# Filler matmuls at the ends of two attention loops and inside a last matmul stage

## The chip, the cores and the metric

The kernel runs on one core of one Trainium2 chip. The metric is the device time of one execution in microseconds (us). TensorE (PE in the rows) does the matmuls, PEld is its loading of weights, DVE is VectorE, ACT is ScalarE, POOL is GpSimd, SP is the engine that here only issues transfers. The span of a profile runs from the first to the last instruction.

## The reference

The input is one 64x64 map of 32 channels. Two triangle multiplications, two triangle attentions (4 heads over 64 keys, once along rows and once along columns), a two-layer transition, and then an involution: a 5x5 kernel worked out per position from the map itself and applied to it.

```python
z = z + tm(z, 0, True)
z = z + tm(z, 1, False)
z = z + ta(z, 0)
zt = jnp.swapaxes(z, 1, 2)
zt = zt + ta(zt, 1)
z = jnp.swapaxes(zt, 1, 2)
x = _ln(z, pt_ln_w, pt_ln_b)
z = z + (jax.nn.relu(x @ pt_1_w + pt_1_b) @ pt_2_w + pt_2_b)
# involution, on the z of above as x
z = jax.nn.relu(gamma * (jnp.einsum('bhwc,cd->bhwd', x, w1) + b1 - mean) / jnp.sqrt(var + BN_EPS) + beta)
kern = jnp.einsum('bhwd,dk->bhwk', z, w2) + b2
out = jnp.einsum('bhwpg,bhwpng->bhwng', kern, patches)
```

## The kernel before, in words

Everything is float32 and stays in SBUF. Each engine has one program written out by hand, and its order is the order in the code; an engine waits only on semaphores (`wait_ge`). Nothing reorders: what stands ahead of a wait on TensorE runs before that wait, what stands behind it runs after.

**Attention** (`attention`, called for `ta0` and `ta1`). The map is cut into 16 tiles (`TILES`), and a loop of 22 turns runs them through a pipeline with lags. In turn t TensorE does, in this order: the four transposes of the probabilities of tile t-3 (L1164); the subtraction of the maximum from the scores of tile t, for t below 16 (L1169); the 16 products of probabilities and values of tile t-4, into small 64x32 pieces (L1187); new scores in even turns up to 12 (L1108, L1114); and in turns 9, 13, 17 and 21 the output projection of a quarter of the map (L1151). Around it ACT does the exponentials (L635) and copies the transposed probabilities out (L641), POOL scales them (L475), DVE sums (L851), ACT and DVE/POOL take the products out and gate them (L647, L487, L860), and DVE adds the residual (L812). Turns 16 to 21 are the end of the loop: no new tile comes in, and the chain of a tile (transpose, copy, product, gating, projection) runs out. In turn 21 the last projection waits for the gating of tile 15. Behind it comes the layer norm of the next stage, first its centring of two halves (L923), which reads the residual's result, and then its variance (L934) with a few filler matmuls (L915).

**Fillers.** `keep_warm(b, n)` issues n matmuls of 128x128 by 256 columns into PSUM bank b, whose result nobody reads. The kernel has 22 such calls on the constant `cst` and three at the start. A float32 matmul leaves two records in the trace, so n calls are 2n records of L915.

**Involution.** After the transition the map goes into a padded buffer `xpad`, from there to memory (`xhop`) and back as shifted copies `xs` in eight transfers. There are 25 units (`UNITS`). Units 0 to 4 (kind B) read `xpad`, units 5 to 24 (kind A) read `xs` and so wait for those transfers. For each unit TensorE makes the kernel weights of both halves (L1266, L1268: float32r matmuls), DVE multiplies 17 of them with the map (L901), ACT and POOL the other 8 (L681, L509; `ON_POOL`), and TensorE sums the products into banks 0 and 1 (`accumulate`: L1248 for kind B, L1250 for kind A). `ACC_AFTER` says after which unit's weights which sums are made. The weights of unit u wait until the product of unit u-3 has left its banks, so those of unit 9 wait for the product of unit 6, the first of DVE that needs `xs`.

Of the kernel before, what the change touches and what calls it, by code (L numbers as in the profile page):

```python
# [61 lines left out]
def build_program(nc, z_rows, z_cols, vecs, consts, selrow, tm_w, tm_rows, ta_w, ta_qk, pt_w, inv_w1, inv_w2, out):  # L62
    with ExitStack() as ctx:
        def sb(name, cols, dt=F32, parts=128):
            return ctx.enter_context(nc.sbuf_tensor(name, [parts, cols], dt))
# [22 lines left out]
        def sig(name):  # L88

            name = shared(name)[0]  # L90
            if name not in signals:
                signals[name] = ctx.enter_context(nc.semaphore(name))
            return signals[name]

        def at(name, count):

            return shared(name)[1] + count

        psum = ctx.enter_context(nc.psum_tensor("psum", [128, 8 * HALF], F32))
        bank = [psum[:, i * HALF:(i + 1) * HALF] for i in range(8)]  # L100
# [5 lines left out]
        cst = sb("cst", 128 * len(CONST))  # L106
# [9 lines left out]
        def K(name):  # L116
            i = CONST.index(name)
            return cst[:, 128 * i:128 * i + 128]
# [10 lines left out]
        folded = sb("folded", 3)  # L129
        w2s = sb("w2s", 2 * KS * 128, F32R)  # L130
        stackid = sb("stackid", C)
        b2shift = sb("b2shift", KS)


# [68 lines left out]
        def half(buf, ch):  # L203
            return buf[:, ch * HALF:(ch + 1) * HALF]
# [30 lines left out]
        TILES = 16  # L235
# [3 lines left out]
        def tile_of(t):  # L239
            return t // GB, t % GB  # L240
# [7 lines left out]
        def value_block(m, g, i2):  # L248

            return ((m // 2) * GB + g) * HALF + ((m % 2) * 2 + i2) * 128  # L250
# [69 lines left out]
        def kern_banks(i):  # L320
            return psum[:, (2 + 2 * (i % 3)) * HALF:(4 + 2 * (i % 3)) * HALF]
# [3 lines left out]

        WARM_START, WARM_LN, WARM_WEIGHTS = 3, 5, 2
        WARM_TRIANGLE, WARM_KERNEL = 2, 4


        LN = {  # L330
# [358 lines left out]
        def _(dve):  # L689
# [14 lines left out]
                                            ALU.mult, ALU.add).then_inc(sig(f"{name}_x"), 1)  # L704

            nc.vector.memset(sq[0][:, 0:256], 0.0).then_inc(sig("blank"), 1)

            dve.wait_ge(sig("in_vec"), at("in_vec", 16))
            nc.vector.tensor_scalar(halfgb[:, :], vec[:, VEC["tm0_gb"]:VEC["tm0_gb"] + 4], 0.5, None, ALU.mult).then_inc(sig("halfgb"), 1)
# [198 lines left out]
        def _(pe):  # L908
            mm = nc.tensor.matmul
# [154 lines left out]
            def attention(st, s, swap, ln_waits):  # L1064
# [40 lines left out]
                def scores(p):  # L1105

                    for t in (2 * p, 2 * p + 1):
                        mm(bank[t % 4], pairr[:, :], bst[:, :], start=True, stop=False, skip_group_check=True)  # L1108
                    for a in range(2):
                        for i2 in range(2):  # L1110
                            for t in (2 * p, 2 * p + 1):
                                m, g = tile_of(t)
                                r = 4 * m + 2 * i2 + a
                                last = mm(bank[t % 4][64 * i2:64 * i2 + 64, :].rearrange("p (h a k) -> p h a k", h=H, a=2)[:, :, a, :],  # L1114
                                          x[C * g:C * g + C, r * N:(r + 1) * N],
                                          Y[C * g:C * g + C, :].rearrange("p (h f) -> p h f", h=H)[:, :, r * N:(r + 1) * N],
                                          start=False, stop=False, skip_group_check=True)
                                if a == 1 and i2 == 1:
                                    last.then_inc(sig(f"{st}_scores"), 1)
# [35 lines left out]
                for t in range(TILES + LAG_OUT):  # L1155
                    if LAG_T <= t < TILES + LAG_T:
                        u = t - LAG_T
                        if u == 0:
                            pe.wait_ge(sig(f"{st}_g_act"), at(f"{st}_g_act", 5))
                        else:  # L1160
                            pe.wait_ge(sig(f"{st}_PT"), at(f"{st}_PT", u))
                        pe.wait_ge(sig(f"{st}_probs"), at(f"{st}_probs", u + 1))
                        for h in range(H):
                            last = nc.tensor.transpose(bank[T_BANK][:, 128 * h:128 * h + 128],  # L1164
                                                       PN[u % 2][:, 128 * h:128 * h + 128], K("ident"))
                        last.then_inc(sig(f"{st}_ptrans"), 1)
                    if t < TILES:
                        pe.wait_ge(sig(f"{st}_max"), at(f"{st}_max", t + 1))
                        mm(bank[t % 4].rearrange("p (a k) -> p a k", k=N), identr[:, :],  # L1169
                           mx[:, 8 * t:8 * t + 8].unsqueeze(2).broadcast_to([128, 8, N]),  # L1170
                           start=False, stop=True, skip_group_check=True).then_inc(sig(f"{st}_lowered"), 1)
                    if LAG_A <= t < TILES + LAG_A:
                        u = t - LAG_A
                        m, g = tile_of(u)
                        pe.wait_ge(sig(f"{st}_PT"), at(f"{st}_PT", u + 1))
                        if u == 0:
                            pe.wait_ge(sig(f"{st}_g_act"), at(f"{st}_g_act", 8))
                        else:
                            if u % 2:
                                pe.wait_ge(sig(f"{st}_avout"), at(f"{st}_avout", u // 2 + 1))  # L1180
                            else:
                                pe.wait_ge(sig(f"{st}_og_dve"), at(f"{st}_og_dve", u // 2))
                        for i2 in range(2):
                            v0 = value_block(m, g, i2)
                            for a in range(2):
                                for h in range(H):
                                    last = mm(bank[AV_BANK + a][C * h:C * h + C, 64 * i2:64 * i2 + 64],  # L1187
                                              vals[64 * a:64 * a + 64, v0 + C * h:v0 + C * h + C],
                                              PT[u % 2][64 * a:64 * a + 64, 128 * h + 64 * i2:128 * h + 64 * i2 + 64],
                                              start=True, stop=True, skip_group_check=True)  # L1190
                        last.then_inc(sig(f"{st}_av"), 1)
                    if t >= 2 and t % 2 == 0 and t + 3 < TILES:
                        pe.wait_ge(sig(f"{st}_exp"), at(f"{st}_exp", t))
                        scores(t // 2 + 1)
                    if t >= LAG_OUT and (t - LAG_OUT) % GB == GB - 1:
                        out_projection((t - LAG_OUT) // GB)

# [30 lines left out]
            pe.wait_ge(sig("w2_ready"), at("w2_ready", 1))  # L1228
            pe.wait_ge(sig("inv_zr"), 2)
            pe.wait_ge(sig("stackid"), at("stackid", 1))  # L1230

            def wait_product(u):

# [7 lines left out]
            def accumulate(n, ch):  # L1241

                for u in ACCUMULATE[n]:
                    wait_product(u)
                for u in ACCUMULATE[n]:
                    kind, i, g = UNITS[u]
                    if kind == "B":
                        last = mm(bank[ch], K("ident"), half(prod[u % NPROD], ch), start=n == 1, stop=False, skip_group_check=True)  # L1248
                    else:
                        last = mm(bank[ch][C * g:C * g + C, :], stackid[:, :], half(prod[u % NPROD], ch), start=False, stop=n == 8,  # L1250
                                  skip_group_check=True)
                if n == len(ACCUMULATE) - 1:
                    last.then_inc(sig("inv_done"), 1)
                elif ch == 1:
                    last.then_inc(sig("inv_acc"), 1)

            for u, (kind, i, g) in enumerate(UNITS):
                if u >= 3:
                    if u - 3 in ON_POOL:
                        pe.wait_ge(sig("inv_kbuf"), ON_POOL.index(u - 3) + 1)  # L1260
                    else:
                        pe.wait_ge(sig("inv_prod_dve"), ON_DVE.index(u - 3) + 1)
                for ch in range(2):
                    pe.wait_ge(sig("inv_zst"), ch + 1)
                    if kind == "B":
                        last = mm(half(kern_banks(u), ch), w2s[:, (KS + i) * 128:(KS + i + 1) * 128], half(zst, ch), start=True, stop=True)  # L1266
                    else:
                        last = mm(half(kern_banks(u), ch), w2s[C * g:C * g + C, i * 128:(i + 1) * 128], half(zst, ch)[C * g:C * g + C, :],  # L1268
                                  start=True, stop=True)
                last.then_inc(sig("inv_kern"), 1)  # L1270
                for n, ch in ACC_AFTER.get(u, ()):
                    accumulate(n, ch)


# [104 lines left out]
```

## Time and profile before

| what | value |
|---|---|
| time, median of 3 runs | 240.35 us |
| the three runs | 243.51, 238.16, 240.35 us |
| the profiled execution's own time | 243.51 us |
| its span | 241.6 us |
| mean granted TensorE clock | 0.977 |
| busy: PE, DVE, ACT, POOL | 90%, 57%, 54%, 38% |

The profiled execution is the slowest of the three. Between its span and its own time lie 1.9 us. A granted clock of 1.00 is TensorE at 2.4 GHz, 0.50 is 1.2 GHz; values between are means of a stretch that holds both.

### The profile page before, as it was taken

What the parts mean: (1) busy time and instruction counts of PE and PEld (TensorE: products, weight loads), DVE (VectorE), ACT (ScalarE), POOL (GpSimd) and SP (SyncE); (2) the same over time, 40 slices, a digit from 0 to 9 for tenths busy, and PEclk for the clock granted to TensorE, in tenths of its full rate; (3) what the DMA queues carried; (4) which work ended last, traced back from release to release, by engine and by line L of the source; (5) the groups of instructions that cost most, each with busy time, mean ns of one, the idle gap of its engine ahead of it and who ended that gap; (6) DMA issues with size and microseconds to landing.
All of it is one profiled execution on the core that took longest, in us unless ns stands there. A gap on an engine that the chain in (4) does not pass through costs nothing.

```text
span 241.6 us, 6516 instructions
## 1 busy us (share of the span) xinstructions
PE 217.4 (90%) x2766; PEld 113.8 (47%) x2766; DVE 138.4 (57%) x246; ACT 130.7 (54%) x218; POOL 92.7 (38%) x107
## 2 busy tenths in 40 slices
PE   7989999899999978999859999789997886899994
PEld 4557544675344435655534444355664341533231
DVE  0441655545884666877730457676885154848882
ACT  2857696485384655655633745665556372314230
POOL 6000006540211227765920003387477300159761
PEclk9999999999999999999986999999999799999999
DMA  6508302323032000000000010000000002780002
GB/s 217 193 5 224 155 0 86 94 87 90 1 133 73 3 0 3 3 4 3 3 4 0 11 24 0 0 3 4 3 3 5 0 0 88 202 174 0 0 3 87
DMA packets 7035, 12.01 MB, mean 50 GB/s; under 512 B 2080, under 2 KB 4000, under 8 KB 6848
## 3 DMA queue, kind: packets, MB, share of 16 engines
q1 hardware_dynamic: 6240, 10.90, 14.9%
q10 hardware_dynamic: 576, 0.70, 0.9%
q8 instruction: 22, 0.36, 0.6%
q14 instruction: 5, 0.04, 0.1%
q0 software_dynamic: 192, 0.00, 0.0%
HBM read 8.82 MB, written 2.79 MB: 48 GB/s over the span
## 4 chain that ended last, share of the span: by engine, by line
PE 66%; ACT 9%; DVE 9%; DMA 7%; issue 5%; POOL 3%; SPq 0%; DVEq 0%; POOLq 0%; ACTq 0%
PE psum L1114 7%; PE psum L1164 7%; PE psum L923 6%; PE psum L1081 6%; PE psum L934 5%; PE psum L1108 4%; PE psum L1250 4%; PE psum L1187 3%; PE psum L998 3%; PE psum L979 3%; PE psum L1268 3%; ACT soft L641 3%; DMA abv<-xhop 2%; DMA xhop<-soft 2%; PE psum L915 2%
## 5 line engine op out<-in xcount | busy, mean ns | idle before, releaser
L475 POOL TENSOR_TENSOR soft<-soft,rinv 128x512 f32<-128x512 f32 x32 | 33.3, 1042 | 24.8 <-DVE rinv L854 24.6
L641 ACT ACTIVATE soft<-psum 128x512 f32<-128x512 f32 x32 | 19.1, 598 | 26.2 <-PE psum L1164 26.2
L841 DVE TENSOR_REDUCE mx<-psum 128x8 fp32r<-128x512 f32 x32 | 21.6, 679 | 15.7 <-PE psum L1114 15.7
L1164 PE MATMUL psum<-cst,soft 128*128 128x128 f32 x128 | 20.9, 286 | 3.6 <-ACT soft L641 1.6
L851 DVE TENSOR_REDUCE rsum<-soft 128x8 f32<-128x512 f32 x32 | 21.5, 673 | 2.8 <-ACT soft L635 2.8
L635 ACT ACTIVATE soft<-psum 128x512 f32<-128x512 f32 x32 | 19.1, 596 | 6.0 <-PE psum L1169 6.0
L466 POOL TENSOR_SCALAR gth<-gth 128x512 f32<-128x512 f32 x16 | 9.5, 619 | 31.5 <-ACT gth L628 31.5
L1164 PEld LDWEIGHTS psum<-cst,soft 128*128 128x128 f32 x128 | 13.4, 140 | 13.2 <-ACT soft L641 8.5
L522 ACT ACTIVATE lnroom<-psum 128x512 f32<-128x512 f32 x14 | 8.4, 598 | 20.2 <-PE psum L923 20.2
L1114 PE MATMUL psum<-Y,x 32*64 32x256 f32 x256 | 17.5, 387 | 0.0
L1187 PE MATMUL psum<-soft,abv 64*32 64x64 f32 x1024 | 14.6, 222 | 2.2 <-ACT y L647 1.3
L1108 PE MATMUL psum<-bst,pairr 128*128 128x512 f32 x32 | 11.7, 447 | 3.8 <-ACT soft L635 2.6
L1081 PE MATMUL psum<-x,wyh 128*128 128x512 f32 x32 | 14.8, 606 | 0.0
L418 POOL COPY abv<-z1T 128x1024 f32<-128x1024 f32 x1 | 1.9, 1939 | 33.3 <-DVE z1T L792 33.3
L934 PE MATMUL psum<-lnroom,cst 128*128 128x512 f32 x28 | 14.6, 645 | 0.0
L1187 PEld LDWEIGHTS psum<-soft,abv 64*32 64x32 f32 x1024 | 9.8, 106 | 9.2 <-issue 7.6
L1169 PE MATMUL psum<-mx,identr 128*128 128x512 f32 x32 | 13.9, 453 | 0.0
L487 POOL TENSOR_TENSOR og<-gth,y 128x256 f32<-128x256 f32 x16 | 11.8, 737 | 2.9 <-ACT y L647 2.9
L1114 PEld LDWEIGHTS psum<-Y,x 32*64 32x64 f32 x256 | 8.2, 131 | 7.9 <-issue 5.8
L860 DVE TENSOR_TENSOR og<-gth,psum 128x256 f32<-128x256 f32 x16 | 7.7, 482 | 7.3 <-PE psum L1187 7.3
L825 DVE COPY Y<-psum 128x512 f32<-128x512 f32 x8 | 5.5, 692 | 10.2 <-PE psum L1081 10.2
L527 ACT ACTIVATE lnroom<-psum,vec 128x512 f32<-128x512 f32 x14 | 9.5, 679 | 3.1 <-PE psum L934 3.1
(180 smaller groups left out, 438.4 us busy)
## 6 DMA issues: line engine op xcount, KB each, us to landing
abv<-xhop SPq DMA_DIRECT2D x8, 272.0 KB, 4.7
gth<-inv_w SPq DMA_DIRECT2D x1, 1600.0 KB, 8.9
hop<-abv SPq DMA_DIRECT2D x2, 512.0 KB, 2.9
abv<-hop SPq DMA_DIRECT2D x8, 128.0 KB, 3.0
tmw<-tm_w SPq DMA_DIRECT2D x2, 384.0 KB, 4.3
z0R<-z_rows SPq DMA_DIRECT2D x2, 256.0 KB, 3.4
z0T<-z_cols SPq DMA_DIRECT2D x1, 512.0 KB, 6.0
hop<-gate SPq DMA_DIRECT2D x1, 512.0 KB, 2.6
```

The source lines that it names most:

```text
L475: pool.tensor_tensor(PN[u % 2][:, :].rearrange("p (a k) -> p a k", k=N), E_[u % NE][:, :].rearrange("p (a k) -> p a k", k=N), rinv[:, 8 * ...
L635: nc.scalar.activation(E_[t % NE], bank[t % 4], ACT.Exp).then_inc(sig(f"{st}_exp"), 1)
L641: nc.scalar.activation(PT[u % 2], bank[T_BANK], ACT.Copy).then_inc(sig(f"{st}_PT"), 1)
L841: nc.vector.tensor_reduce(mx[:, 8 * t:8 * t + 8], bank[t % 4].rearrange("p (a k) -> p a k", k=N), AX_X, ALU.max, negate=True).then_inc(sig ...
L851: nc.vector.tensor_reduce(rsum[:, 8 * u:8 * u + 8], E_[u % NE].rearrange("p (a k) -> p a k", k=N), AX_X, ALU.add).then_inc(sig(f"{st}_sum" ...
L923: mm(bank[cb[ch]], K("center"), half(src, ch), start=name not in LN_OF_SUM, stop=True, skip_group_check=True).then_inc(sig(f"{name}_center ...
L934: mm(bank[vb[ch]], K("mean"), half(sq[sset], ch), start=True, stop=True).then_inc(sig(f"{name}_var"), 1)
L1081: mm(bank[YBANKS[ch][h]], wyh[:, s * 512 + h * 128:s * 512 + (h + 1) * 128], half(x, ch), start=True, stop=True).then_inc(sig(f"{st}_yproj ...
L1108: mm(bank[t % 4], pairr[:, :], bst[:, :], start=True, stop=False, skip_group_check=True)
L1114: last = mm(bank[t % 4][64 * i2:64 * i2 + 64, :].rearrange("p (h a k) -> p h a k", h=H, a=2)[:, :, a, :], x[C * g:C * g + C, r * N:(r + 1) ...
L1164: last = nc.tensor.transpose(bank[T_BANK][:, 128 * h:128 * h + 128], PN[u % 2][:, 128 * h:128 * h + 128], K("ident"))
L1187: last = mm(bank[AV_BANK + a][C * h:C * h + C, 64 * i2:64 * i2 + 64], vals[64 * a:64 * a + 64, v0 + C * h:v0 + C * h + C], PT[u % 2][64 * ...
```

## The change

Two tables of numbers are added. `WARM_TAIL` puts `keep_warm(0, n)` behind the products of turns 16 to 20 of both attention loops, ahead of the output projection of the turn: 2, 2, 2, 3 and 4 calls, 13 a loop. The calls of turns 19 and 20 stand next to each other. `WARM_COPIES` puts 3 matmuls behind the weights and sums of unit 7 of the involution and 6 behind the weights of unit 8. These have the same shape (128x128 by 256 columns, float32) but take zeros as weights, from a new tile `nothing` that DVE clears at the start, and add to bank 0, so that the sums there do not change. TensorE waits once for `nothing`.

```diff
+        nothing = sb("nothing", 128)
...
+        WARM_TAIL = {TILES: 2, TILES + 1: 2, TILES + 2: 2, TILES + 3: 3, TILES + 4: 4}
+        WARM_COPIES = {7: 3, 8: 6}
...
             nc.vector.memset(sq[0][:, 0:256], 0.0).then_inc(sig("blank"), 1)
+            nc.vector.memset(nothing[:, :], 0.0).then_inc(sig("nothing"), 1)
...
                         scores(t // 2 + 1)
+                    if t in WARM_TAIL:
+                        keep_warm(0, WARM_TAIL[t])
                     if t >= LAG_OUT and (t - LAG_OUT) % GB == GB - 1:
                         out_projection((t - LAG_OUT) // GB)
...
             pe.wait_ge(sig("stackid"), at("stackid", 1))
+            pe.wait_ge(sig("nothing"), at("nothing", 1))
...
                 for n, ch in ACC_AFTER.get(u, ()):
                     accumulate(n, ch)
+                for _ in range(WARM_COPIES.get(u, 0)):
+                    mm(bank[0][:, 0:256], nothing[:, :], cst[:, 0:256], start=False, stop=False, skip_group_check=True)
```

TensorE at the end of the first attention loop, before: turns 16 to 21, and the layer norm's first lines. (`soft` holds the probabilities, `abv` the values, `og` the gated products, `cst` the constants.)

```order
L1164 MATMUL psum<-cst,soft 128x128 x4
L1187 MATMUL psum<-soft,abv 32x64 x16
L1164 MATMUL psum<-cst,soft 128x128 x4
L1187 MATMUL psum<-soft,abv 32x64 x16
L1151 MATMUL psum<-og,wohalf 32x256 x4
L1164 MATMUL psum<-cst,soft 128x128 x4
L1187 MATMUL psum<-soft,abv 32x64 x32
L1151 MATMUL psum<-og,wohalf 32x256 x4
L923 MATMUL psum<-z1R,cst 128x512 x2
```

The same place now; lines behind the change have moved by 4, so L919 is the filler, L1168 the transposes, L1191 the products, L1155 the projection and L927 the centring.

```order
L1168 MATMUL psum<-cst,soft 128x128 x4
L1191 MATMUL psum<-soft,abv 32x64 x16
L919 MATMUL psum<-cst 128x256 x2
L1168 MATMUL psum<-cst,soft 128x128 x4
L1191 MATMUL psum<-soft,abv 32x64 x16
L919 MATMUL psum<-cst 128x256 x2
L1155 MATMUL psum<-og,wohalf 32x256 x4
L1168 MATMUL psum<-cst,soft 128x128 x4
L1191 MATMUL psum<-soft,abv 32x64 x16
L919 MATMUL psum<-cst 128x256 x2
L1191 MATMUL psum<-soft,abv 32x64 x16
L919 MATMUL psum<-cst 128x256 x7
```

Four blocks came in: one behind each of the products of tiles 12, 13 and 14, and seven calls between the products of tile 15 and the last projection. The second loop has the same.

TensorE in the involution, before, from the sums behind unit 6 on: the weights of unit 7, a sum, the weights of units 8 and 9.

```order
L1268 MATMUL psum<-zst,w2s 128x512 x2
L1248 MATMUL psum<-gth,cst 128x512
L1268 MATMUL psum<-zst,w2s 128x512 x2
L1248 MATMUL psum<-lnroom,cst 128x512
L1268 MATMUL psum<-zst,w2s 128x512 x4
L1248 MATMUL psum<-gth,cst 128x512
```

The same place now (L1275 is the weights, L1255 the sum, L1281 the new matmuls):

```order
L1275 MATMUL psum<-zst,w2s 128x512 x2
L1255 MATMUL psum<-gth,cst 128x512
L1275 MATMUL psum<-zst,w2s 128x512 x2
L1255 MATMUL psum<-lnroom,cst 128x512
L1281 MATMUL psum<-cst,nothing 128x256 x3
L1275 MATMUL psum<-zst,w2s 128x512 x2
L1281 MATMUL psum<-cst,nothing 128x256 x6
L1275 MATMUL psum<-zst,w2s 128x512 x2
L1255 MATMUL psum<-gth,cst 128x512
```

The weights of unit 8 now stand behind three new matmuls, and those of unit 9 behind six more.

## Rows read from the trace of the kernel before

**Rows 1.** The page: busy time by engine, and the granted clock in 40 slices
```profile
PE 217.4 (90%) x2766; PEld 113.8 (47%) x2766; DVE 138.4 (57%) x246; ACT 130.7 (54%) x218; POOL 92.7 (38%) x107
...
PEclk9999999999999999999986999999999799999999
```

**Rows 2.** Stretches of 1 us at both loop ends: busy time, clock, DMA
```profile
123.00:124.00 1.00, 0.46 (x32) 0.33 (x32) 0.22 (x1) 0.99 (x1) 0.74 (x1) 1.00 0.03 8
124.00:125.00 1.00, 0.38 (x4) 0.23 (x8) 0.37 (x1) 0.30 (x1) 0.00 (x0) 0.83 0.08 16
125.00:126.00 1.00, 0.70 (x8) 0.00 (x0) 0.24 (x1) 0.00 (x0) 0.00 (x0) 0.50 0.00 0
...
131.00:132.00 1.00, 1.00 (x3) 0.29 (x3) 0.00 (x0) 0.26 (x1) 0.00 (x0) 0.76 0.00 0
...
189.00:190.00 1.00, 1.00 (x9) 0.44 (x3) 0.46 (x1) 0.00 (x0) 0.50 (x3) 0.76 0.00 0
...
192.00:193.00 1.00, 1.00 (x3) 0.37 (x2) 0.00 (x0) 0.07 (x1) 0.00 (x0) 0.54 0.00 0
```

**Rows 3.** The chain of waits, end of the first loop (start, us, what)
```profile
122.04 0.55 PE psum L1187 x28
...
123.14 0.55 PE psum L1187 x28
...
124.62 1.11 PE psum L1151 x8
...
126.30 3.78 PE psum L923 x4
130.08 2.48 PE psum L934 x4
132.56 2.16 PE psum L915 x10
```

**Rows 4.** The chain of waits, end of the second loop
```profile
184.93 0.38 PE psum L1187 x32
...
188.85 0.64 PE psum L1151 x8
189.49 3.61 PE psum L923 x4
193.10 1.81 PE psum L934 x4
```

**Rows 5.** The chain of waits: the same centring in an earlier layer norm
```profile
63.68 1.98 PE psum L923 x4
```

**Rows 6.** Instructions in order of time, TensorE at the end of the second loop
```profile
183.52 0.45 PE L1187 MATMUL psum<-soft,abv 64*32 64x64 f32 x32
...
184.28 0.66 PE L1164 MATMUL psum<-cst,soft 128*128 128x128 f32 x4 [0.30 <-ACT soft L641]
...
186.40 0.46 PE L1187 MATMUL psum<-soft,abv 64*32 64x64 f32 x32
...
187.53 0.46 PE L1187 MATMUL psum<-soft,abv 64*32 64x64 f32 x32 [0.67 <-ACT y L647]
```

**Rows 7.** Instructions in order of time, involution, units 7 to 9
```profile
216.22 1.12 PE L1248 MATMUL psum<-lnroom,cst 128*128 128x512 f32 x2
...
217.28 0.73 PE L1268 MATMUL psum<-zst,w2s 32*128 32x512 f32 x2
...
218.51 0.73 PE L1268 MATMUL psum<-zst,w2s 32*128 32x512 f32 x2 [0.50 <-DVE lnroom L901]
```

**Rows 8.** The chain of waits, involution
```profile
211.32 5.83 DMA abv<-xhop
...
219.24 1.05 PE psum L1248 x2
220.30 0.65 PE psum L1268 x3
...
234.86 3.61 PE psum L1250 x32
```

## Prediction, made before the result was known

> **What bounds the kernel now.** I read the page first. TensorE is busy 90% of the span, far ahead of any other engine, and its granted clock is full in all but three of forty slices [rows 1]. So two questions decide: where was the clock low, and is TensorE on the path where the new matmuls stand? The 1 us stretches answer the first. The clock is at 1.00 up to 124, falls inside 124 to 125, stays at 0.50 (1.2 GHz) and is back inside 131 to 132; at the second loop's end it falls inside 189 to 190 and is back inside 192 to 193 [rows 2]. Just ahead of the first fall TensorE was busy 0.46 of 1 us. These are the two places after which the change adds its 13 calls each. The page's three low slices of 6 us are these two places, two slices for the first and one for the second [rows 1]. In the involution every slice is at the top digit.
>
> The chain of waits answers the second question. At both loop ends it runs through TensorE's products, the gating on DVE, the last projection, the centring and the variance [rows 3, 4]. In the involution it comes out of the transfers that bring the shifted map (5.83 us, landing at 217.15), passes one product on DVE, and from 218.51 [rows 7] to 238.47 it is TensorE alone, fifteen pieces with no hole between them, of which the first after 218.51, the next and the last stand in [rows 8]. There TensorE is the bound, with DVE and POOL waiting for it now and then.
>
> **What the low clock costs, and so what can be won.** At the first end the projection takes 1.11 us in the chain against 0.64 at the second end, where the clock was still full; the centring 3.78 against 1.98 in an earlier layer norm; the variance 2.48 against 1.81 [rows 3, 4, 5]. That is 0.47 + 1.80 + 0.67 = 2.94 us. At the second end only the centring suffered: 3.61 - 1.98 = 1.63 us [rows 4, 5]. Together 4.6 us. From the profiled execution's 243.51 us this leaves 238.9 us, close to the fastest of the three runs, 238.16 us. So the spread of the runs is plausibly this clock, and 238.2 is the best that fillers costing nothing could reach: 0.9% under the median.
>
> The Trainium skill prices it otherwise. Its page "TensorE: Matmul & The Clock Gate" (Terms) takes the penalty as throttled time times one less the clock ratio. Reading the stretches of [rows 2] as throttled time, 6.8 us and 3.4 us, gives an estimate of 5.1 us in place of 4.6, and a final sum of 248.7 instead of 249.2. I keep the chain's 4.6, since some of the throttled time lies beside waits.
>
> **The price of one filler.** Five existing calls stand in the chain with 2.16 us at full clock [rows 3], so one costs 0.43 us of TensorE. The new ones have the same shape and type; that nine of them hold zeros I count as no difference.
>
> **The loop ends.** What counts is how long TensorE stands still at each block. The 16 products of a tile occupy it 0.38 us from their start to the start of what follows at once [rows 4]. I take the second end, with starts from [rows 6]. Turn 16: the products start at 183.52, are through at 183.90, the next transposes start at 184.28; 0.38 us are free, two calls take 0.86, so 0.48 is added. Turn 17: the projection followed at once, as the products' 0.38 us in the chain say, so all 0.86 is added; behind it everything of tiles 14 and 15 moves along, since TensorE's transposes set them off. Turn 18: from 186.78 (186.40 + 0.38) to 187.53 are 0.75 us free, 0.11 is added. Turns 19 and 20: from 187.91 to 188.85, where the projection had to wait for the gating, are 0.94 us free, and seven calls take 3.02: 2.08 added. Sum 3.53 us. At the first end turns 16 and 17 look alike (0.48 + 0.86); turn 18 has 122.42 to 123.14, 0.72 free, 0.14 added; the last has 123.52 to 124.62, 1.10 free, 1.92 added [rows 3]. Sum 3.40 us. All of it lands on the path, since the projection, the residual and the centring follow one another.
>
> Bounds for one end: if all that stands in turns 16 to 18 found cover, only the last block would count, 1.9 to 2.1 us; if none of the waits gave cover, 13 calls, 5.6 us. I take the step-by-step sums, which rest on the starts.
>
> **The involution.** The three calls behind unit 7 stand in front of the weights of unit 8, which in the trace start at 217.28, right behind the sum that began at 216.22 [rows 7]: no free time, 1.30 us added, start at 218.58. Then unit 8's weights stream 0.44 us (two parts of 0.22, from the pieces of L1268 and the transition behind them [rows 8]: 0.65 to the next sum, of which I read 0.21 as the change from float32r to float32). Then that change, 0.22, six calls of 0.43, 2.59, and the change back, 0.19 (a sum of one half takes 1.05 in the chain where two parts of 0.43 stream [rows 8]). Unit 9's weights then start at 222.02 instead of 218.51: 3.5 us later. The only cover is what TensorE stood idle between units 8 and 9, waiting for the product of unit 6. If the two changes of type cost nothing it is 3.1 us; if no cover is used it is 4.3. Nothing behind it takes this back: from unit 9 to the end TensorE is the chain, so a later start is a later end. The clock was full here, so these nine calls win nothing in this execution.
>
> The other additions: DVE's clearing of `nothing` stands at the start, ahead of a wait for a transfer, and costs nothing; the wait for it on TensorE comes 200 us later; nothing is queued behind it that could start sooner.
>
> **Sum.** 243.51 + 3.40 + 3.53 + 3.5 - 4.6 = 249.3 us against the profiled execution; from the fastest run, which I take to have had the full clock, 238.16 + 10.4 = 248.6 us. I forecast 249.0 us, 3.6% over the median of 240.35. A difference of under 2% counts as none.
>
> **Rivals.** First, not slower: the nine matmuls of the involution cost nothing because the shifted map lands late. It is one mechanism: they fill TensorE's wait ahead of unit 9 in full if the landing comes some 3.5 us later than 217.15. Then the time is 238.16 + 6.9 = 245.1 us, just inside 2%. For it speaks that a transfer's time can differ between executions; against it, that the landing would have to be that late in runs that end at 238.16 as well, where there is no room for it.
>
> Second, the fillers do not do what they are for: the clock falls nevertheless in the loop ends, since the transposes and small products between them stay as sparse as they were. Then the savings of 4.6 are gone and the last seven calls run at half clock, 3.0 us more each end where the fall comes before them: 249.3 + 4.6 + 3.0 = 256.9 us with one such end. Against it: seven full-array matmuls stand directly ahead of the projection, and existing blocks of that kind (132.56, five calls) run at full clock [rows 3].
>
> Third, more cover than I see in turns 16 to 18, where POOL and ACT and not TensorE may be last: 1.4 us less at each end, 246.3 us.
>
> Fourth, faster by over 2%, under 235.5 us: the low clock would have to cost more in the timed runs than in the slowest of them, which is the profiled one. I see no row for that.
>
> **How the numbers follow.** Forecast (247 to 252 us): 0.63. Third rival (245.2 to 247): 0.13. First rival and lesser mixtures within 2%: 0.18. Faster: 0.03. Second: 0.03, counted as slower. The range of 244.0 to 252.0 leaves out the second rival (0.03), faster (0.03) and what of the same lies under 244 (0.12), 0.18 in all, and holds the bounds of the involution (3.1 to 4.3). Faster 0.03, same 0.18, slower 0.79.
>
> **What would show it.** In the changed kernel's profile: the clock at 1.00 through both loop ends and the centring back at 1.98 us in the chain; seven filler calls of 3.0 us in the chain between the last products and the projection; the distance from the last products' start to the projection's start some 3.4 us instead of 1.3 to 1.5; the weights of unit 9 starting some 4.9 us behind the landing of the shifted map instead of 1.4. I am wrong if TensorE's queue reaches unit 8 well ahead of the landing, or if the clock's dips in the timed runs of the kernel before are costlier than in this trace.

## The result, and the profile after

The changed kernel takes 252.04 us in the median (249.62 to 253.21, four runs) against 240.42 us for the kernel before: 1.050 times as long, 95% interval 1.0375 to 1.0635. Forecast were 249.0 us and a range up to 252.0. The direction and most of the size were right, the number was 3 us short and the result lies just outside the range. The profiled execution took 250.86 us with a span of 248.9 us.

The page of the changed kernel, with the clock in 40 slices under the busy time:

```profile
PE 229.2 (92%) x2836; PEld 124.8 (50%) x2836; DVE 138.8 (56%) x247; ACT 130.5 (52%) x218; POOL 92.8 (37%) x107
...
PEclk9999999999999999999999999999999999999999
```

The three low slices of [rows 1] are gone. All nine executions on record of the changed kernel have a mean clock of 0.993 or more; of the 50 of the kernel before that ran beside the experiments only 11 have. So the fillers as a whole hold the clock. That those at the loop ends do it there is not shown by this: the kernel `copies_only` below has none there, and its profile shows no fall at the loop ends either. To see what the fillers cost, two more rows of the kernel before are needed, the transposes of tile 13 at both loop ends (instructions in order of time, TensorE):

```profile
118.28 0.63 PE L1164 MATMUL psum<-cst,soft 128*128 128x128 f32 x4 [0.70 <-POOL soft L475]
```
```profile
182.96 0.52 PE L1164 MATMUL psum<-cst,soft 128*128 128x128 f32 x3 [0.66 <-POOL soft L475]
```

The same places of the changed kernel, in its chain of waits (start, us, what), the second loop's end and the layer norm behind it:

```profile
184.28 0.63 PE psum L1168 x4
184.91 0.39 PE psum L1191 x32
185.29 1.06 PE psum L919 x4
186.36 0.44 PE psum L1168 x4
186.79 0.38 PE psum L1191 x32
187.18 1.06 PE psum L919 x4
188.24 0.57 PE psum L1155 x8
188.81 0.59 PE psum L1168 x4
189.39 0.38 PE psum L1191 x32
189.78 1.06 PE psum L919 x4
190.84 0.38 PE psum L1191 x32
191.22 3.22 PE psum L919 x14
194.44 0.57 PE psum L1155 x8
195.01 1.91 PE psum L927 x4
196.92 1.81 PE psum L938 x4
```

The chain is now TensorE alone from the transposes to the projection, no wait between. Its centring takes 1.91 us against the 3.61 of [rows 4]. But a block of two calls takes 1.06 us and one of seven 3.22: 0.43 a call and 0.20 more for each block. The first end has the same pieces, with 1.98 us for the centring.

The involution of the changed kernel, chain of waits:

```profile
220.09 1.05 PE psum L1255 x2
221.15 1.29 PE psum L1281 x6
222.44 0.66 PE psum L1275 x2
223.10 2.79 PE psum L1281 x12
225.89 0.66 PE psum L1275 x2
...
242.17 3.61 PE psum L1257 x32
245.78 0.02 issue
245.81 0.60 ACT Y L686
```

Landmark by landmark (starts of the instructions in order of time; the projection there starts at 128.84 and 194.37, the sum at unit 7 at 220.02, unit 9's weights at 225.82):

| stretch | before | after | difference | forecast |
|---|---|---|---|---|
| start to tile 13's transposes, first loop | 118.28 | 118.75 | +0.47 | 0 |
| to the last projection | 6.34 | 10.09 | +3.75 | +3.40 |
| to tile 13's transposes, second loop | 58.34 | 55.44 | -2.90 | -2.94 |
| to the last projection | 5.89 | 10.09 | +4.20 | +3.53 |
| to the sum at unit 7 | 27.37 | 25.65 | -1.72 | -1.63 |
| to unit 9's weights | 2.29 | 5.80 | +3.51 | +3.5 |
| to ACT's copy of the result | 19.98 | 19.99 | 0 | 0 |

The sum is 7.3 us, as between the spans (241.6, 248.9). The 0.47 us ahead of everything that the change touches in this table is a difference between executions: in a second profile of the changed kernel (`changed_again`) the transposes of tile 13 start at 117.65, earlier than before.

Where the shifted map lands in the changed kernel, and where unit 9's weights start (instructions in order of time):

```profile
221.50 2.48 DVE L905 SCALAR_TENSOR_TENSOR lnroom<-psum,b2shift,abv 128x1024 f32<-128x1024 f32 x2 [4.10 <-DMA abv<-xhop]
...
225.82 0.73 PE L1275 MATMUL psum<-zst,w2s 32*128 32x512 f32 x2
```

From DVE's first product of the shifted map to unit 9's weights are 4.3 us; the forecast of "some 4.9" had the map landing half a microsecond earlier.

### The profile page after: what moved, and what is told of

Read it like the earlier page. It is cut to its first block, busy times and chain, and to the rows that moved or that the text cites. A ratio compares the mean times of both kernels' runs of the same rounds, so it can differ in the third digit from the quotient of the medians.

```text
span 248.9 us, 6657 instructions
## 1 busy us (share of the span) xinstructions
PE 229.2 (92%) x2836; PEld 124.8 (50%) x2836; DVE 138.8 (56%) x247; ACT 130.5 (52%) x218; POOL 92.8 (37%) x107
## 4 chain that ended last, share of the span: by engine, by line
PE 74%; DVE 9%; ACT 7%; issue 4%; POOL 3%; DMA 2%; ACTq 0%; DVEq 0%; POOLq 0%
PE psum L919 7%; PE psum L1118 7%; PE psum L1168 6%; PE psum L1085 6%; PE psum L927 5%; PE psum L938 4%; PE psum L1112 4%; PE psum L1257 4%; PE psum L1275 4%; PE psum L1255 3%; PE psum L1191 3%; PE psum L1002 3%; PE psum L983 3%; ACT soft L644 2%; DMA gate<-tm_rows 2%
## 5 line engine op out<-in xcount | busy, mean ns | idle before, releaser
L919 PE MATMUL psum<-cst 128*128 128x256 f32 x96 | 24.5, 390 | 0.0
L1168 PE MATMUL psum<-cst,soft 128*128 128x128 f32 x128 | 20.8, 286 | 3.0 <-POOL soft L478 1.4
L919 PEld LDWEIGHTS psum<-cst 128*128 128x128 f32 x96 | 17.4, 190 | 5.4 <-issue 2.9
L1168 PEld LDWEIGHTS psum<-cst,soft 128*128 128x128 f32 x128 | 13.6, 141 | 12.4 <-ACT soft L644 6.8
L1191 PE MATMUL psum<-soft,abv 64*32 64x64 f32 x1024 | 14.6, 222 | 0.7 <-ACT gth L631 0.6
L938 PE MATMUL psum<-lnroom,cst 128*128 128x512 f32 x28 | 13.8, 617 | 0.0
L1191 PEld LDWEIGHTS psum<-soft,abv 64*32 64x32 f32 x1024 | 9.6, 106 | 8.0 <-issue 8.0
```

The lines of the kernel that those rows point to most:

```text
L919: mm(bank[b][:, 0:256], operand[:, 0:128], operand[:, 0:256], start=True, stop=True, skip_group_check=True)
L938: mm(bank[vb[ch]], K("mean"), half(sq[sset], ch), start=True, stop=True).then_inc(sig(f"{name}_var"), 1)
```

## The experiments

All are the changed kernel with other numbers in its two tables, and in some one more edit. "Ratio" is the time against the kernel before, run beside it, with its 95% interval. The clock given is each execution's mean. The kernel before ran beside all of them, from 237.4 to 248.2 us at means of 1.0 down to 0.95, with medians of 241.55 to 243.46 us; so medians of different sets compare only to 1 or 2 us.

**The loop ends and the involution apart.** First the loop ends alone:

```diff
-        WARM_COPIES = {7: 3, 8: 6}
+        WARM_COPIES = {}
```

> The fillers at the two loop ends alone, no matmuls in the involution. Theory A (every block of fillers is TensorE time on the path: n calls cost 0.43 n + 0.20 us less the wait it fills, as the changed kernel's chain shows 1.06 for two and 3.22 for seven): the last projection starts 10.1 us behind tile 13's transposes at both ends against 6.3 and 5.9 before, the clock is full at both ends, the weights of unit 9 again start about 1.4 us behind the landing; span about 245.4 us (248.9 - 3.5), time 3.5 us under the changed kernel's 252.0, so 248.5. Theory B (the loss is in the involution, the loop ends pay for themselves by the clock): time about 240.4 to 241, as before.

Measured: 251.81 us (250.86 to 253.16), ratio 1.049 [1.040, 1.058], clock 0.973 to 0.980. Taking the nine matmuls away gave nothing back. Both theories missed: the span was to be 245.4 and is 251.2. The chain of waits of this kernel in the involution says where it went:

```profile
216.85 5.83 DMA abv<-xhop
222.68 0.03 issue
222.71 1.29 DVE lnroom L905
224.00 0.04 issue
224.04 0.78 PE psum L1275 x2
224.82 2.01 PE psum L1255 x2
```

The sum behind unit 9 takes 2.01 us where [rows 8] have 1.05. Its stretches of 4 us (busy time of PE, PEld, DVE, ACT and POOL, then the clock):

```profile
220.00:224.00 4.00, 3.08 (x8) 0.89 (x6) 1.29 (x2) 0.89 (x1) 1.20 (x2) 1.00 0.44 83
224.00:228.00 4.00, 3.96 (x9) 1.39 (x9) 2.37 (x2) 0.23 (x1) 3.48 (x2) 0.57 0.00 0
228.00:232.00 4.00, 4.00 (x9) 1.42 (x10) 2.04 (x2) 1.90 (x2) 2.00 (x1) 0.50 0.00 0
232.00:236.00 4.00, 4.00 (x17) 0.81 (x16) 1.96 (x3) 0.59 (x2) 2.00 (x1) 0.65 0.02 4
```

The clock falls to 1.2 GHz as unit 9 starts and stays there some 10 us, though TensorE is now busy throughout. From unit 9's weights (224.04) to ACT's copy (248.12) are 24.1 us instead of 20.0. From the sum at unit 7 to unit 9's weights are 2.75 us here (221.29 to 224.04) against 5.80 in the changed kernel, so the nine matmuls cost 3.05 us and their absence 4.1. This profile also has a fall at 26 to 31 us, ahead of everything that the change touches.

Then the nine matmuls alone, with an empty `WARM_TAIL`:

> The nine matmuls of the involution alone. Theory A: unit 9's weights start 5.8 us behind the start of the sum at unit 7 as in the changed kernel, against 2.3 before; nothing is taken back behind; clock at the loop ends low or full as it happens in the kernel before, time 240.4 + 3.5 = 243.9 us. Theory B: the nine matmuls carry nearly the whole loss, 250 us or more. A third: they prevent a fall of the clock in some executions of the kernel before, and cost less than 3.5 in the medians, 241 to 242.

Measured: 242.87 us (242.29 to 247.03), ratio 1.011 [1.002, 1.020], clock 0.979 to 0.999, a span of 240.3 in the profile. The kernel before, in the execution at a clock of 1.0 beside it, has a span of 236.6, so some 3.7 us are the price. The median is only 1.3 us above that of the kernel before (241.55): it lies between the first expectation (243.9) and the third (241 to 242).

**Parts of the loop ends.** `WARM_COPIES` is empty in all of these.

```diff
+        WARM_TAIL = {TILES: 2, TILES + 1: 2, TILES + 2: 2}        # between_only
+        WARM_TAIL = {TILES + 3: 3, TILES + 4: 4}                  # last_seven
+        WARM_TAIL = {TILES + 4: 2}                                # last_two
```

> The two-call blocks of turns 16 to 18 alone at both ends. Theory A: each block costs 1.06 less the wait it fills (0.38, 0, 0.75), 2.05 us an end, 4.1 us in all on a full clock: 238.2 + 4.1 = 242.3 if the clock holds, with the projection 8.0 us behind tile 13's transposes; 246 to 247 if the clock falls at both ends nevertheless. Rival (POOL and ACT set the pace of these turns and hide the blocks): projection still 6 us behind, time 238.2 to 240.4.

Measured: 249.32 us (248.05 to 251.15), ratio 1.039 [1.029, 1.049], clock 0.964 to 0.966 in every execution. The last projection starts 7.8 us behind tile 13's transposes at the second end against 5.9 before: the blocks are on the path, the rival is out. The clock holds at both ends without the seven calls, but falls at 154 to 165 us and in the involution, which the expectation had not in it; hence 249.3 us and not 242.3.

> Only the seven calls ahead of the last projection at each loop end. Theory A: a block of 3.22 us against a wait of about 1.0 adds 2.1 to 2.3 us at each end, so the span at full clock is 236.5 + 4.4 = 240.9 us, the time 242.9, and 4 us more if the clock falls in the involution as in tail_only. Rival (the fillers between the transposes are what throws the clock later, as between_only's mean of 0.965 could say): mean clock 0.993 or more here.

Measured: 248.13 us (245.79 to 249.11), ratio 1.029 [1.016, 1.042], clock 0.965 to 0.984. The clock again falls in the involution (24.0 us from unit 9 to ACT's copy), so the blocks between the transposes are not what brings it down later. The time is 1.2 us above the 246.9 that the expectation has with such a fall; this profile has a second one, at 25 to 30 us.

> Two filler calls only, ahead of the last projection of each loop (turn 20), nothing else. Theory A: the block of 1.06 us nearly fits the wait of 0.94 and 1.10 us ahead of the projection, so it costs 0.1 us at each end at most; if it holds the clock the time is near 238 to 238.5, if it does not the clock falls as in some runs of before and the median is 240.5. Rival (what holds the clock is the whole of the thirteen calls): clock of the core 0.97 to 0.98 in the slow ones, no gain.

Measured: 238.82 us (238.40 to 240.56), clock 0.993 to 1.0, ratio 0.996 [0.987, 1.004]. No fall in the profile, span 236.4; the time is 0.3 us over the upper end of what was expected for a clock that holds.

**Is it a later start of the involution?** `shift_17` and `shift_8` are last_two with 17 and 8 more fillers in a layer norm that lies ahead of the second loop:

```diff
-                layer_norm(f"{st}_ln", ln_waits, 0 if s == 0 else None)
+                layer_norm(f"{st}_ln", ln_waits, 0 if s == 0 else WARM_LN + 17)
```

> last_two (two calls at each end) plus 17 more filler calls in the first layer norm of the second loop, far from both loop ends: everything behind comes 7.3 us later, as dense as tail_only's, with no other fillers at the loop ends. If the moment decides (the involution reached at another time finds another state of the clock), the clock falls in the involution or at a loop end in most runs, mean 0.97 to 0.985, time 238.5 + 7.3 + 2 to 4. If the fillers at the loop ends themselves decide, the mean stays at 0.993 to 1.0 and the time is 245.8.

> As shift_17 with 8 more calls, 3.4 us later. If the moment decides, the mean clock differs from both shift_17 and last_two, in this or the other direction; if the fillers at the loop ends decide, mean 0.993 to 1.0, time 238.5 + 3.4 = 241.9.

> The changed kernel once more, for its medians beside the runs below and a second look at where the clock is low. Theory A (blocks on the path, and the nine matmuls of the involution hold a clock that the fillers at the loop ends would otherwise see fall there): median 251 to 253, mean clock 0.993 to 1.0, the involution's sums with weights at full clock (20.0 us from unit 9's weights to the end of the sums). Rival (the runs of 253 us of before now come from the same falls as tail_only's): some run with a mean clock under 0.985.

Measured: shift_17 249.29 us (248.43 to 251.67), clock 0.978 to 0.986; shift_8 245.80 us (245.03 to 247.21), clock 0.979 to 0.986; the changed kernel again 250.81 us (249.85 to 252.56), ratio 1.044 [1.034, 1.055], clock 0.993 to 1.0. Both shifted kernels fall in the involution, with nothing but two calls at the loop ends; so the loop ends' fillers are not needed for the fall. But "the moment" as a time does not hold: shift_8 reaches unit 9 at 217.32 us and falls, the kernel before reaches it at 218.51 and does not. What goes with the fall at this place is how long TensorE stood before unit 9, waiting for the product of unit 6. These are the instructions of shift_17 there, TensorE, to be laid beside [rows 7]:

```profile
219.27 0.73 PE L1275 MATMUL psum<-zst,w2s 32*128 32x512 f32 x2
...
221.18 0.73 PE L1275 MATMUL psum<-zst,w2s 32*128 32x512 f32 x2 [1.18 <-DVE lnroom L905]
```

That wait is 1.18 us here, 0.96 in tail_only, 1.19 in last_seven, 0.99 in between_only, 0.93 in shift_8: five with a fall. It is 0.50 in the kernel before, and the row has none in last_two and last_one: no fall. Its length follows the landing. From the issue on ACT of the second half's write to the first product that reads the shifted map are 12.7 us in the kernel before, 12.1 to 12.3 in last_two and last_one, and 13.1 to 13.3 in the five.

**The nine matmuls on a shifted kernel.**

> shift_17 with the nine zero matmuls of the change. If they are what holds the clock in the involution: no stretch under 1.00 there, and 3.5 us for the matmuls against the 3 to 4 us of the fall that shift_17 had: median 249 to 250, as shift_17's 249.3, at a mean clock of 0.993 to 1.0. If not: 252 to 253 with a mean of 0.98.

Measured: 250.49 us (249.69 to 251.16), clock 0.991 to 0.999; in the profile no fall. They hold the clock here too, and again cost about what they save: medians 1.2 us apart, ratios 1.035 and 1.039.

**The wait made by itself.** `late_landing` has one call at each loop end, no shift, and one small transfer ahead of the second half's copies:

```diff
+        WARM_TAIL = {TILES + 4: 1}
...
                 sp.wait_ge(sig(f"xhop{ch}"), at(f"xhop{ch}", 16))
+                if ch == 1:
+                    sp.wait_ge(sig("nothing"), at("nothing", 1))
+                    sp.dma_start(pause[:, :], nothing[0:16, :]).then_inc(sig("pause"), 16)
+                    sp.wait_ge(sig("pause"), at("pause", 16))
```

`late_landing_filled` adds `WARM_COPIES = {8: 6}` to it, `shift_17_two` adds `{8: 2}` to shift_17.

> last_one with one small extra transfer, waited for, ahead of the second half's four copies of the shifted map: the map lands some 1.5 to 2.5 us later and nothing else changes. If it is TensorE's wait ahead of unit 9 behind which the clock falls (fallen in the five profiles in which it was 0.93 us or longer, held in those with 0.50 or less), the clock falls here too, at 213 to 222 us, although no filler or shift stands ahead: 238.3 + 2 + 2.5 to 4 = 243 to 244.5 us in most executions, mean 0.97 to 0.985. If it is the shift or the fillers ahead that matter: 240.3 and 0.993 to 1.0.

> late_landing with six zero matmuls behind the weights of unit 8: 2.8 us of TensorE in a wait of about 2.5 to 3. If they hold the clock, it stays at 1.00 in the involution and the time is 240.5 to 241.5, 2 to 4 us under late_landing. If not, equal to late_landing or above.

> shift_17 with two zero matmuls behind the weights of unit 8, which the wait of 1.2 us there covers but for 0.1 us. If filling that wait is all that the change's nine matmuls do for the clock: no fall in the involution, time 249.3 - 2.5 to 3.5 = 246 to 247, 3.5 us under shift_17_copies. If nine are needed: 249 to 250 with a mean of 0.98.

Measured: late_landing 244.82 us over ten runs (243.04 to 247.06), ratio 1.020 [1.011, 1.029], clock 0.972 to 0.979 in all ten. Filled: 243.53 us over ten (240.56 to 248.04), ratio 1.006 [0.998, 1.013], clock 0.993 to 1.0 in eight of ten. In late_landing, TensorE's weights of units 8 and 9 and the sum behind:

```profile
214.03 0.73 PE L1280 MATMUL psum<-zst,w2s 32*128 32x512 f32 x2
216.66 0.73 PE L1280 MATMUL psum<-zst,w2s 32*128 32x512 f32 x2 [1.90 <-DVE lnroom L910]
217.32 1.27 PE L1260 MATMUL psum<-gth,cst 128*128 128x512 f32 x2
```

and its stretches of 4 us:

```profile
214.00:218.00 4.00, 2.10 (x7) 0.88 (x6) 2.67 (x3) 1.11 (x1) 2.57 (x2) 1.00 0.02 3
218.00:222.00 4.00, 4.00 (x11) 1.32 (x12) 2.28 (x2) 1.11 (x1) 3.14 (x2) 0.52 0.00 0
222.00:226.00 4.00, 4.00 (x16) 0.90 (x13) 2.48 (x2) 1.11 (x1) 2.80 (x2) 0.50 0.00 0
```

The same in late_landing_filled:

```profile
213.90 2.86 PE L1286 MATMUL psum<-cst,nothing 128*128 128x256 f32 x12
217.20 0.73 PE L1280 MATMUL psum<-zst,w2s 32*128 32x512 f32 x2 [0.44 <-DVE lnroom L910]
```
```profile
214.00:218.00 4.00, 3.56 (x15) 2.53 (x16) 2.14 (x2) 1.11 (x1) 2.04 (x1) 1.00 0.18 34
218.00:222.00 4.00, 4.00 (x15) 1.75 (x16) 3.34 (x4) 1.50 (x2) 3.78 (x3) 1.00 0.00 0
```

Only the six matmuls differ between the two kernels. The map landed 0.5 us later in the profile with them, so unit 9 starts 0.5 us later, and yet the result is copied at 237.17 us instead of 240.66. Here, then, the wait brings the fall, and filling it holds the clock.

The length of a wait is no rule for other places. In shift_8 the clock also falls inside 90 to 91 us, behind a wait of 1.32 us in the first loop, and the kernel before has the same wait and keeps a clock of 1.00 there:

```profile
88.37 0.74 PE L1112 MATMUL psum<-bst,pairr 128*128 128x512 f32 x2 [1.32 <-ACT soft L638]
```
```profile
89.26 0.73 PE L1108 MATMUL psum<-bst,pairr 128*128 128x512 f32 x2 [1.32 <-ACT soft L635]
```

The fall of tail_only at 26 to 31 us has no wait at all ahead of it in the 6 us before: TensorE is busy 4.00 of 4 us in both 20 to 24 and 24 to 28, on small matmuls in part. What decides at those places stays open.

The median of late_landing_filled is above the 240.5 to 241.5 expected. The three of its executions at a clock of 1.0 took 240.6 to 241.3 us; the others have falls (the profile has one at 25 to 30 us). shift_17_two: 248.15 us (246.41 to 257.09, four runs), two of them at 0.999 with 246.4 and 247.0 as expected, one at 0.946. In its profile the involution keeps the clock on two matmuls instead of nine; the median is 2.3 us under shift_17_copies, with too wide a spread to call it 3.5.

**Versions to beat both.** `last_two_again` is last_two in five rounds, `last_one` has `{TILES + 4: 1}`, `two_and_one` is last_two with `WARM_COPIES = {8: 1}`.

> Two calls ahead of each last projection, in five rounds, for a verdict against the kernel before. If the two calls hold the clock at the loop ends and cost 0.1 us each: 238.4 to 239 with a mean clock of 0.993 to 1.0 in most executions, 1% under before. If the first look was luck: the same spread as before, 238.5 to 245.

> One call ahead of each last projection: a block of 0.43 + 0.20 us, inside the wait of about 1.0, so it costs nothing, span 236.4 at full clock. If two calls are needed to hold the clock, the mean falls to 0.96 to 0.98 in most executions and the time to 240.5 to 242, as before; if one does, 238.3.

> last_two and one zero matmul behind unit 8. It costs 0.43 for the call and 0.41 for the two changes of type, less the 0.79 us that TensorE has free there, so 0.05 to 0.1 us: 238.5 to 239. If the clock in the involution needed it in some executions, fewer runs above 239.5 than last_two has.

Measured: last_two_again 242.86 us (238.13 to 245.31), ratio 0.988 [0.977, 0.999], clock 0.963 to 1.0; last_one 239.67 us (238.21 to 243.22), ratio 0.987 [0.980, 0.994], clock 0.979 to 1.0; two_and_one 241.47 us over twelve (238.63 to 245.70), ratio 1.003 [0.997, 1.010]. The first look at last_two was partly luck: falls remain in it, in its second profile at 27 to 31 us and at 92 to 106 us, in the first loop. two_and_one came out above its 238.5 to 239. One call fits the wait, as last_one's chain shows at the second end:

```profile
184.29 0.46 PE psum L1191 x29
184.75 0.63 PE psum L919 x2
185.38 0.23 issue
185.61 0.64 PE psum L1155 x8
186.25 1.91 PE psum L927 x4
```

0.63 us of filler, 0.23 us left ahead of the projection, centring at full clock. The intervals of last_one and of last_two_again lie below the kernel before, by 1.3% and 1.2%, the second only just; neither is a difference of 2%. last_one's median is 11 to 12 us under those of the changed kernel. At a full clock it is like the kernel before (a span of 236.3 us against 235.5 to 236.7). But four of its six executions have a mean of 0.993 or more, and three of the 17 of the kernel before beside it. That the one call holds the clock at the loop ends is likely by this and not shown: copies_only and between_only have no call there, and their profiles show no fall there either.

## Why the prediction was wrong, step by step

**What bounds the kernel, and the price of the low clock**: right. The two ends gave back 2.90 and 1.72 us against 2.94 and 1.63 forecast. The throttled-time rule of the Trainium skill's page "TensorE: Matmul & The Clock Gate" (Terms) had made it 5.1 in all; the measured 4.6 is the chain's. Some details were off and changed nothing: the calls stand ahead of the two falls and not behind them; the chain has 17 pieces behind 218.51 and not fifteen; by the sum's own 249.3 the skill's rule gives 248.8 us, and the third rival 246.4.

**The loop ends**: this is the step that failed in the sum. The mechanism was right, the term was too small, 6.9 us for both ends where 7.95 were measured. "Five existing calls stand in the chain with 2.16 us" was read from a block behind a 512-column matmul. Behind the small products each block also pays 0.20 us, which the sum put at nothing. Four blocks an end make 0.8 us, part of it covered: 3.75 and 4.20 us instead of 3.40 and 3.53. Why a block pays it was not tried; the three matmuls behind a full-size float32 sum take 1.29 us, exactly 3 x 0.43, so it goes with what stands ahead.

**The involution**: from the sum at unit 7 to unit 9's weights the forecast was 3.5 us more and 3.51 were measured, since TensorE is busy throughout and no wait is left in it. A second step failed here without showing in the sum: "so these nine calls win nothing in this execution". That was right for the kernel before, in which the wait ahead of unit 9 was 0.50 us, and it was carried over to the changed one. With the fillers at the loop ends in, the shifted map lands half a microsecond later, and without the nine matmuls the wait is 0.96 us and the clock falls: tail_only took 251.81 us, no less than the changed kernel's 252.04 and 250.81. So the nine are 3 us of the path and still no part of the loss; the loop ends' fillers bring the loss in both forms, by their own length or by the fall that follows. The first rival's late landing was real, but by half a microsecond, not 3.5.

**The sum**: against the profiled execution I had 249.3 us, and it took 250.86. The loop ends' 1.0 us and the 0.47 us of scatter ahead of them make up the difference. The median is another 1.2 us higher, and for that the sum had no term; I had put every execution at a full clock. The median lies between 251.05 and 253.02 us. The executions of 253.21 and 253.02 us have a mean clock of 0.993 and spans of 250.2 and 251.1, where those at 1.0 have 247.8. That is more than the clock seems to cost, since at 0.993 changed_again has spans of 249.4 and 249.6. And 251.05 us is an execution at a clock of 1.0 with the short span of 247.8: 3.3 us lie between its span and its time, and 3.0 in that of 253.21, where most have 1.8 to 2.1. What these are made of is not in a profile and stays open. The experiments show places where the clock can fall that I had not counted: 25 to 31, 90 to 94, 92 to 106 and 154 to 165 us. In the second set of executions (changed_again) the median is 250.81 us, inside the range, so that the first lay just outside it is in part the draw; the missing 1.0 us of the loop ends is not.

The second and fourth rival did not come. Nor did the third: between_only adds 1.6 us at the first end (118.31 to 126.29, 6.34 before) and 1.9 at the second, three blocks of 1.06 us an end less 1.5 and 1.3 of cover, where the prediction's waits give 1.1 of cover and the rival wanted all of it.

## What to carry to other kernels

A filler in front of a wait costs its whole length less the wait, so count the wait first: seven calls in a wait of 1 us cost 2.2 us an end, one call there costs nothing. A change that delays a stage can move waits in it, here those for transfers, and with them the places where the clock falls; judge a filler by the kernel that it will stand in, not by the trace of the one before. A block of fillers is dearer than its calls where it follows small matmuls.

## What the runs showed of the hardware

At one place, ahead of unit 9 of the involution, the clock fell behind a single wait of 0.93 to 1.90 us of TensorE in six profiled kernels, and not behind one of 0.50 or 0.44. The fall began 0.2 (tail_only) to 2.5 us (shift_8) after TensorE had gone on. The clock then stayed at 1.2 GHz for about 7 us in three of them and about 10 in the other three, with TensorE busy without a gap, at a price of 2.4 to 4.1 us. Elsewhere the same wait of 1.32 us had a fall behind it in one kernel and none in another. The same executable, the kernel before, spread over 237.4 to 248.2 us at means of 1.0 to 0.95. From issue to first use the transfers of the shifted map took 13.1 to 13.3 us in the five kernels with a fall and without the extra transfer, 0.4 to 1.2 us longer than in the kernel before, last_two and last_one; why is open.
